# RWKV stage: VectorE forms the gated result's low part two normalisations earlier, and the mixed input's low part ahead of a centring

**Trace summary.** One profiled execution on the slowest core, in us unless ns is written; L12 is line 12 of the kernel. 1 busy time (PEld: TensorE's weight loads), 2 busy tenths in 40 slices (PEclk: granted clock), 3 DMA queues, 4 the chain that ended last, 5 costly groups with the idle time before them and its releaser, 6 DMA issues. The chain is left out here.

```text
span 5848.7 us, 65675 instructions
## 1 busy us (share of the span) xinstructions
PE 4817.7 (82%) x21952; PEld 3201.3 (55%) x21952; DVE 3981.0 (68%) x6440; ACT 3155.8 (54%) x5776; POOL 2193.6 (38%) x1157
## 2 busy tenths in 40 slices
PE   5898896888857777777669999999967999998986
PEld 3666664556622222222246666666645666666664
DVE  6888883222268888888667777777736777777773
ACT  4555553333355565655436655665544666566664
POOL 0222222222246766766523333333322343343343
PEclk8999998999989999999879999999988999999998
DMA  1000002000000000000010000000010000000000
GB/s 49 26 32 29 25 22 88 0 0 0 0 13 15 14 11 14 14 14 11 27 41 12 12 16 12 16 12 15 8 43 4 15 23 16 19 23 16 19 19 22
DMA packets 32823, 112.39 MB, mean 19 GB/s; under 512 B 4816, under 2 KB 5776, under 8 KB 32144
## 3 DMA queue, kind: packets, MB, share of 16 engines
q1 hardware_dynamic: 32528, 108.71, 5.0%
HBM read 66.75 MB, written 41.94 MB: 19 GB/s over the span
## 5 line engine op out<-in xcount | busy, mean ns | idle before, releaser
L1161 POOL TENSOR_TENSOR mb_h<-mb_h,mb_crow 128x1024 f32<-128x1024 f32 x256 | 671.0, 2623 | 388.3 <-DVE mb_h L1101 388.3
L1730 DVE CUSTOM_DVE_ANT_0 tr_work<-tr_ps,tr_mask 128x256 f32<-128x256 f32 (+1 forms) x1024 | 337.8, 386 | 516.9 <-issue 515.6
L1591 ACT ACTIVATE tr_work<-tr_work,tr_nmax 128x256 f32<-128x256 f32 (+1 forms) x1024 | 480.8, 471 | 347.9 <-DVE tr_nmax L1730 346.5
L1928 POOL TENSOR_TENSOR tr_work<-tr_work 128x512 f32<-128x512 f32 x256 | 327.9, 1303 | 727.7 <-DVE tr_work L1759 727.7
L1101 DVE TENSOR_TENSOR_SCAN mb_h<-mb_abar,mb_ps 128x1024 f32<-128x1024 f32 x256 | 585.2, 2286 | 15.4 <-issue 2.8
L874 PE MATMUL mb_ps<-mb_h,mb_ident 128*128 128x512 f32 x1024 | 555.6, 671 | 0.0
L565 POOL TENSOR_TENSOR rw_k2l<-rw_k2f,rw_k2h 128x1024 fp32r<-128x1024 f32 x64 | 168.2, 2630 | 737.0 <-ACT rw_k2h L354 737.0
L862 PE MATMUL mb_ps<-mb_rows,mb_pick 96*128 96x512 bf16 x512 | 163.3, 402 | 320.5 <-DVE mb_ps L1094 314.0
L1871 POOL TENSOR_TENSOR tr_hidl<-tr_work,tr_hidh 128x512 fp32r<-128x512 f32 x192 | 246.2, 1296 | 435.0 <-ACT tr_hidh L1620 430.3
L1390 PE MATMUL tr_ps<-tr_ident,tr_work 128*128 128x128 f32 x1792 | 254.6, 284 | 115.7 <-DVE tr_work L1824 115.5
L1824 DVE TENSOR_SCALAR tr_work<-tr_work,tr_rinv 128x256 f32<-128x256 f32 (+1 forms) x1024 | 338.0, 393 | 9.0
(11 more groups left out here) (275 smaller groups left out, 12306.8 us busy)
## 6 DMA issues: line engine op xcount, KB each, us to landing
rw_xin<-x_dram SPq DMA_DIRECT2D x16, 512.0 KB, 3.5
rw_xo<-x_dram SPq DMA_DIRECT2D x16, 512.0 KB, 3.5
x_rw<-rw_xo SPq DMA_DIRECT2D x16, 512.0 KB, 2.6
X<-x_rw SPq DMA_DIRECT2D x16, 512.0 KB, 3.2
x_mid<-X SPq DMA_DIRECT2D x16, 512.0 KB, 2.7
z_mid<-mb_z SPq DMA_DIRECT2D x16, 512.0 KB, 2.6
tr_zin<-z_mid SPq DMA_DIRECT2D x16, 512.0 KB, 3.2
z_next<-tr_zf SPq DMA_DIRECT2D x16, 512.0 KB, 3.1
```

The costliest lines, as they stand in the source:

```text
L1161: nc.gpsimd.tensor_tensor(hst[st % DEEP][:], hst[st % DEEP][:], crow[st % ROWS][:].unsqueeze(1).broadcast_to([P, CH, T]), ALU.mult).then_i ...
L1591: last = nc.scalar.activation(prob[:, n, first:], prob[:, n, first:], ACT.Exp, scale=-1.0, bias=nmax[:, n:n + 1], accum_out=rsum[:, n:n + 1])
L1730: nc.vector.tensor_tensor_reduce(prob[:, n, first:], both_banks[:, n, first:], mask[:, first:], -1.0, 3.0e38, ALU.add, ALU.min, nmax[:, n: ...
L1928: last = nc.gpsimd.tensor_tensor(dst[:, :, e], dst[:, :, e], src[:, :, 1 - e], ALU.add)
```

**Starting point.**

- median of three runs: 5848.62 us (5841.94 to 5850.87)
- profiled execution, its time: 5850.77 us
- its span: 5848.7 us, mean granted clock 0.942
- TensorE matmuls busy: 4817.7 us (82%)
- VectorE busy: 3981.0 us (68%)
- ScalarE busy: 3155.8 us (54%)
- GpSimd busy: 2193.6 us (38%)

**Computes.**

```python
def _time_mix_block(x, ...):
    xm = _mix(x, time_mix, combined_mix)       # neighbours in time
    k = jnp.exp(jnp.minimum(xm @ Wk.T, K_CLAMP))
    v = xm @ Wv.T
    r = xm @ Wr.T
    wkv = _wkv(time_decay, time_first, k, v)   # two scans over time, a quotient
    return jax.nn.sigmoid(r) * wkv @ Wo.T

def _channel_mix_block(x, ...):
    xm = _mix(x, time_mix, combined_mix)
    k = jnp.square(jax.nn.relu(xm @ Fk.T))     # 256 -> 1024
    kv = k @ Fv.T                              # 1024 -> 256
    return jax.nn.sigmoid(xm @ Fr.T) * kv

x = _ln(x, ln1_g, ln1_b)
x = x + _time_mix_block(x, ...)
x = _ln(x, ln2_g, ln2_b)
x = x + _channel_mix_block(x, ...)
```

**Change tried.** Two blocks of VectorE's order in a step move; no instruction is added or taken away, and no other engine's order changes. The low part of the gated result (`rwo`, the input of the projection by `Wo`) moves from behind the "l" normalisation to right behind the second squared relu. The centring of `x2` moves behind the low part of the mixed input.

```diff
                 if live(b):
                     squared_relu(i, b, 1)
+                if live(f):
+                    dve.wait_ge(G["rw"], nth(i, f))
+                    low(rwo, kv, "rwh", "rwl", nth(i, f))
                 if live(n):
                     normalise(i, n, "n")
                 if live(b):
                     squared_relu(i, b, 2)
                 if live(l):
                     normalise(i, l, "l")
-                if live(f):
-                    dve.wait_ge(G["rw"], nth(i, f))
-                    low(rwo, kv, "rwh", "rwl", nth(i, f))
                 if live(b):
                     squared_relu(i, b, 3)
                 if live(n):
...
                     dve.wait_ge(G["o"], nth(i, f))
                     nc.vector.tensor_tensor(x2[:], y1f[f % 2][:, :, 1:T + 1], ps[:, V_BANK:V_BANK + 2], ALU.add) \
                         .then_inc(G["x2"], 1)
-                    dve.wait_ge(G["x2"], nth(i, f))
-                    centre(i, f, "b", x2[:])
                 if live(n):
                     dve.wait_ge(G["xm"], nth(i, n))
                     low(xm["n"], tmp["n"], "xh", "xl", nth(i, n))
+                if live(f):
+                    dve.wait_ge(G["x2"], nth(i, f))
+                    centre(i, f, "b", x2[:])
```

**After the run.** New time over old: 1.0031, so close to no change.

The changed kernel took 5867.11 us (median of nine runs, 5859.34 to 5869.6) against 5848.21 us for the kernel before on the same chip: a ratio of 1.0031, 95% interval 1.0021 to 1.0041, or 18.9 us slower. The profiled execution took 5867.06 us, with a span of 5865.0 us and a mean granted clock of 0.942, as before. The spans differ by 5865.0 - 5848.7 = 16.3 us.

The account below looks back on a forecast made before the run. It took the RWKV stage's repeating step of about 54.2 us, with TensorE nearly always at work, as the bound. +1.6 us in 14 steps gave +22 us; with a possible clock dip, likeliest +26 us: 5875 us, range 5855 to 5898.

Parts of the forecast that it names:

- VectorE would stand idle about 3.3 us for the high part: RWKV step: VectorE arrives at 551.5, but ScalarE forms the gated result's high part only from 553.78 to 554.82.
- The pause of TensorE ahead of the projection by `Wo`: RWKV step: the gated result's low part ends near 556.3 instead of 558.26, so TensorE starts the projection 2.0 us sooner.
- The delay would pass to ScalarE and GpSimd: Behind the late "n" normalisation, ScalarE's affine pair and later work move by 2.8 us; GpSimd's last low part ends near 517.1.
- 1.6 us a step in 14 steps, 22 us: TensorE's last back projection comes about 1.6 us later in each step with all three batches live: +22 us.
- a slack of 1.2 us: Between GpSimd's last low part ending at 514.32 and TensorE's last back projection at 515.48; forecast as used up.
- A second dip of the clock could add 0 to 2 us a step: TensorE's clock could dip again behind the new pause in the RWKV step, adding 0 to 2 us a step.
- The second move buys nothing: Mixed input's low part ahead of the centring only fills time in which VectorE waited for the mean; no gain.
- The strongest way to the other side, 5820 us,: Earlier projection avoids the clock dip, later chain has more slack: about 2 us won a step; faster by over 0.2%: 0.10.

**Why the prediction was right, and where its terms were off.**

**The main cause.** The changed order made the kernel 18.9 us slower because the first layer norm's normalisation stands behind a wait of 3.4 us on VectorE. The operation that moved ahead of it, the low part of the gated result, needs a high part that ScalarE makes late in its own order. With that normalisation alone put back ahead of the low part, both moves otherwise kept, the kernel took 5829.6 us instead of 5867.1 us, and VectorE still waited 2.26 us a step for the same high part. So it is not the wait that costs, but what stands behind it: ScalarE needs the normalisation for its affine pair, has the last relu and high parts of the hidden rows behind that in its order, and GpSimd and then TensorE wait for those.

**VectorE would stand idle about 3.3 us for the high part.** Right: 3.38 us in one step, 50.7 us over 16 steps. The pause of TensorE ahead of the projection by `Wo` was forecast to shrink by 2.0 us and did, from 3.88 to 1.80 us.

**The delay would pass to ScalarE and GpSimd.** Right: the affine pair came 2.6 us later against ScalarE's high part (forecast 2.8), and GpSimd's last low part started 2.6 us later. TensorE waited 42.7 us for GpSimd's low parts, 29 times, where it had waited 1.5 us once.

**1.6 us a step in 14 steps, 22 us.** The mechanism held, the size was too large: the 14 steps lost 16.3 us, 1.2 us each. Without the first and the last of them, which lost 2.5 and 1.4 us, seven took 54.2 us before and five took 55.0 us; in the changed kernel all twelve took 55.6 us. The forecast used up a slack of 1.2 us, the time from the end of GpSimd's last low part to TensorE's last back projection, as read in one step of the shorter kind. The five longer steps are those in which TensorE's clock was low over the whole projection, which took 5.2 us instead of 4.1 to 4.4; there the slack was 2.0 us (570.52 against 566.11 + 2.40), and the loss only 0.6 us. The seven shorter steps lost 1.4 us. This is less than 1.6 because the first two matmuls of the last back projection took 1.03 us when they overlapped with those ahead, and 0.71 us behind a pause: they started 1.7 us later, the next two 1.4 us. A slack should have been read in several steps.

**A second dip of the clock could add 0 to 2 us a step.** Of the likeliest +26 us, 4 us stood for this term. The dip moved, and it cost nothing. The views by window of the kernel before show a granted clock of 1.00 at first in the pause, then 0.57, and 0.50 (1.2 GHz) all through the projection, and 1.00 (2.4 GHz) behind it; columns are length, busy time of PE, PEld (loading of weights), DVE, ACT and POOL, the clock, and the DMA's share and GB/s:

```profile
554.50:556.50 2.00, 0.00 (x0) 0.00 (x0) 2.00 (x1) 1.97 (x4) 1.54 (x1) 1.00 0.00 0
556.50:558.30 1.80, 0.00 (x0) 0.00 (x0) 1.76 (x2) 1.80 (x3) 0.00 (x0) 0.57 0.00 0
558.30:563.60 5.30, 5.24 (x12) 4.18 (x13) 5.03 (x4) 1.15 (x2) 2.46 (x1) 0.50 0.00 0
563.60:569.00 5.40, 5.40 (x25) 4.34 (x24) 1.52 (x2) 2.01 (x2) 2.89 (x2) 1.00 0.00 0
```

The Trainium skill, "TensorE: Matmul & The Clock Gate", section "What's actually happening", says that the throttled state is the default and that activity releases it; the windows above agree.

In the changed kernel five of the 14 steps still had the clock low in part of the projection. In the other nine the projection ran at 1.00 and took 2.9 us (401.25 to 404.11); TensorE then stood still for 2.65 us, and in eight of these steps the clock fell in the back projections behind that pause:

```profile
401.20:404.20 3.00, 2.95 (x13) 2.45 (x14) 3.00 (x3) 1.85 (x3) 0.00 (x0) 1.00 0.00 0
409.50:412.00 2.50, 2.28 (x8) 1.90 (x9) 2.46 (x4) 0.40 (x1) 0.07 (x1) 0.83 0.00 0
412.00:414.00 2.00, 2.00 (x6) 1.56 (x5) 1.93 (x2) 1.61 (x2) 0.32 (x1) 0.50 0.00 0
```

```profile
409.72 0.70 PE L251 MATMUL rw_ps<-rw_k2h,rw_wh 128*128 128x512 f32 x2 [2.65 <-POOL rw_k2l L566]
...
416.33 0.70 PE L251 MATMUL rw_ps<-rw_k2h,rw_wh 128*128 128x512 f32 x2 [0.28 <-POOL rw_k2l L566]
```

Both kinds of step took 55.6 us. Where the dip fell in the back projections, TensorE waited 0.28 us for GpSimd's last low part, and elsewhere 1.54 us. So neither what the clock cost there nor what it spared in the projection reached the kernel's time.

**The second move buys nothing.** Right for the move alone: with the mixed input's low part ahead of the centring as the only change the kernel took 5847.9 us against 5847.6 us. Whether it adds to the first move stays open: the first move alone cost 15.8 us and both cost 18.9 us, with intervals that overlap.

**The strongest way to the other side, 5820 us,** asked that the earlier projection escape the low clock and that the later chain have more slack. The first came true in nine of 14 steps, the second did not. The gain was there, but not in this order: it came to 18 us once the normalisation was back in its place.

**TensorE's pause was not the limit by itself.** With the high part formed early on ScalarE, TensorE's idle time ahead of the projection fell from 66.0 to 7.7 us over the stage, and the kernel took 5847.9 us, the time of before. Its wait for GpSimd's low parts had risen from 1.5 to 64.9 us: so the chain to GpSimd's last low part, and not the pause, held the step.

**What to carry to other kernels.**

Before an operation is moved up in an engine's fixed order, look up when its last input is made; if that is late, everything behind the new place inherits the wait, so let the operations that feed other engines' chains go first. A pause of TensorE is worth only the slack of the next thing that it waits for, and that slack differs from step to step. An order that is right by its waits can still put a two-input operation right behind GpSimd's start.

**What the runs showed of the hardware that was not expected.**

With the changed order and ScalarE's high part formed early, the "n" normalisation took 3.18 us in the mean of 16 instead of 1.22. In one step GpSimd's subtraction started at 500.76, when VectorE was still at the operation ahead until 500.87, and ended at 503.17. VectorE's next two-input operation, that normalisation, which had nothing to wait for, started at 500.79 and ended at 504.25, 1.1 us after GpSimd. So GpSimd, asking while VectorE was busy, got in between two of its operations that stood back to back.

The same meeting fell on the "l" normalisation in the kernel before, 2.98 us in the mean:

```profile
552.72 3.32 POOL L565 TENSOR_TENSOR rw_k2l<-rw_k2f,rw_k2h 128x1024 fp32r<-128x1024 f32 x1 [4.65 <-ACT rw_k2h L354]
...
553.91 3.22 DVE L452 TENSOR_TENSOR rw_work<-rw_work,rw_rstd_l 128x1024 f32<-128x1024 f32 x1
```
